# Four sets of masked keys on ScalarE, signalled in two pairs, behind an early table load

### What does this kernel compute?

```python
for i in range(2):
    Xn = layernorm(X, ln1_w[i], ln1_b[i])
    Q, K, V = Xn @ WQ[i], Xn @ WK[i], Xn @ WV[i]        # per head
    Q = Q * cosq + rotate_every_two(Q) * sinq
    K = K * cosk + rotate_every_two(K) * sink
    scores = einsum('bhsk,bhtk->bhst', Q, K) * Dm       # Dm: decay mask per head
    Y = groupnorm(scores @ V)
    Y = silu(Xn @ WG[i]) * Y @ WO[i] + X
    Yn = layernorm(Y, ln2_w[i], ln2_b[i])
    X = silu(Yn @ ffn_w1[i] + b1[i]) @ ffn_w2[i] + b2[i] + Y
```

### What does the change do?

ScalarE makes all four masked copies of the keys. It raises one semaphore after the first two and one after the last two, and TensorE waits for the second only ahead of the third of its four pairs of heads in chunk 0. VectorE's two copies go. A one-column Silu ahead of the copies puts the load of the gates' function table before the wait for the keys.

```diff
+                silu_of = sb("silu_of", [P, 1], tmp)
...
-                        def part_keys(n):            # on VectorE
-                            s = stream(n)
-                            dve.wait_ge(k_ready, n + 1)
-                            for h in (2, 3):
-                                last = nc.vector.tensor_scalar(k_part[s][:, h], k[s][:], col("quarter", h), None, ALU.mult)
-                            last.then_inc(k23_ready, 1)
...
-                                part_keys(f)
                                 decay_keys(f)
...
+                        def load_gates():
+                            nc.scalar.activation(silu_of[:], ones[:, 0:1], ACT.Silu)
...
                         def part_keys(n):            # on ScalarE
                             s = stream(n)
                             act.wait_ge(k_ready, n + 1)
-                            for h in (0, 1):
-                                last = nc.scalar.activation(k_part[s][:, h], k[s][:], ACT.Copy, scale=col("quarter", h))
-                            last.then_inc(k01_ready, 1)
+                            for heads2, ready in (((0, 1), k01_ready), ((2, 3), k23_ready)):
+                                for h in heads2:
+                                    last = nc.scalar.activation(k_part[s][:, h], k[s][:], ACT.Copy, scale=col("quarter", h))
+                                last.then_inc(ready, 1)
...
                             if f is not None:
+                                load_gates()
                                 part_keys(f)
                                 gates(f)
                                 values(f)
...
                         def score(n, c):             # on TensorE
                             if c == 0:
                                 pe.wait_ge(k01_ready, n + 1)
-                                pe.wait_ge(k23_ready, n + 1)
...
                             for h in (0, 4, 1, 5, 2, 6, 3, 7):
+                                if c == 0 and h == 2:
+                                    pe.wait_ge(k23_ready, n + 1)
```

### What did one profiled run look like?

How to read it: one execution, slowest core, us unless ns; L and a number is a source line. 1 busy time by engine, 2 the same in 40 slices (tenths; PEclk the granted TensorE clock), 3 DMA queues, 4 the chain that set the end, 5 groups by cost and what they waited for, 6 DMA issues and landing times. The chain is left out here.

```text
span 2138.2 us, 26299 instructions
## 1 busy us (share of the span) xinstructions
PE 1682.4 (79%) x9660; PEld 925.5 (43%) x9660; DVE 1664.1 (78%) x3023; ACT 1363.9 (64%) x1659; POOL 1233.3 (58%) x722
## 2 busy tenths in 40 slices
PE   3345899999999982899988998148999999999810
PEld 3122444444444430566666666124444444444300
DVE  4943899999999883778888886637999999999722
ACT  1114899999999880344443443038999999998810
POOL 2674677777887513433344333546677778775146
PEclk9767999999999986999999999569999999999865
DMA  3354323443333313000000000142244333334112
GB/s 161 138 211 143 103 77 132 138 130 103 123 99 95 127 45 99 19 10 7 7 21 16 9 9 11 33 144 89 84 138 138 118 114 108 107 102 127 46 46 77
DMA packets 51586, 187.25 MB, mean 88 GB/s; under 512 B 10593, under 2 KB 12161, under 8 KB 44674
## 3 DMA queue, kind: packets, MB, share of 16 engines
q0 software_dynamic: 42912, 156.31, 22.9%
q1 hardware_dynamic: 8546, 29.26, 3.6%
HBM read 144.60 MB, written 40.93 MB: 87 GB/s over the span
## 5 line engine op out<-in xcount | busy, mean ns | idle before, releaser
L1371 PE MATMUL psum<-basis_h_b,w_b 128*128 128x512 f16 x1140 | 321.6, 385 | 28.1 <-DVE basis_l_b L1133 27.2
L1371 PE MATMUL psum<-basis_h_a,w_a 128*128 128x512 f16 x1140 | 321.3, 384 | 28.2 <-DVE basis_l_a L1133 27.4
L1133 DVE TENSOR_TENSOR basis_l_b<-tbuf_b,basis_h_b 128x1024 f16<-128x1024 f32 (+1 forms) x220 | 254.5, 1165 | 0.0
L1133 DVE TENSOR_TENSOR basis_l_a<-tbuf_a,basis_h_a 128x1024 f16<-128x1024 f32 (+1 forms) x220 | 254.4, 1164 | 0.0
L209 POOL DMA_INDIRECT mw_b<-mw_d,w_row x38 | 217.6, 5726 | 27.0 <-PE psum L1371 19.4
L209 POOL DMA_INDIRECT mw_a<-mw_d,w_row x38 | 217.4, 5722 | 27.2 <-PE psum L1371 19.5
L1252 ACT ACTIVATE tbuf_a<-tbuf_a 128x1024 f32<-128x1024 f32 (+1 forms) x200 | 204.3, 1021 | 6.3
L1252 ACT ACTIVATE tbuf_b<-tbuf_b 128x1024 f32<-128x1024 f32 (+1 forms) x200 | 204.2, 1021 | 6.3
L1128 DVE CAST basis_h_a<-tbuf_a 128x1024 f16<-128x1024 f32 (+1 forms) x220 | 145.5, 661 | 74.6 <-ACT tbuf_a L1252 53.3
L1128 DVE CAST basis_h_b<-tbuf_b 128x1024 f16<-128x1024 f32 (+1 forms) x220 | 145.5, 661 | 57.3 <-ACT tbuf_b L1252 36.0
L1371 PEld LDWEIGHTS psum<-basis_h_b,w_b 128*128 128x128 f16 x1140 | 112.1, 99 | 169.0 <-issue 38.4
(11 more groups left out here) (378 smaller groups left out, 3831.9 us busy)
## 6 DMA issues: line engine op xcount, KB each, us to landing
w_raw<-in_w SPq DMA_DIRECT2D x8, 1024.0 KB, 12.0
w_d<-w_hl SPq DMA_DIRECT2D x8, 512.0 KB, 4.5
w_d<-w_hl SPq DMA_DIRECT2D x4, 1024.0 KB, 5.7
x_all<-in_x SPq DMA_DIRECT2D x1, 2048.0 KB, 8.1
mw_raw<-in_mw SPq DMA_DIRECT2D x2, 1024.0 KB, 15.0
mw_d<-mw_hl SPq DMA_DIRECT2D x2, 1024.0 KB, 5.0
out<-x_all SPq DMA_DIRECT2D x8, 256.0 KB, 2.1
rows_d<-route_rowbuf,slot POOLq DMA_INDIRECT x64
```

Source lines behind the costliest of these rows:

```text
L1133: nc.vector.tensor_tensor(basis_l[:, q % RB, at], tbuf[:, q % RT, at], basis_h[:, q % RB, at], ALU.subtract).then_inc(dve_low, 1)
L1371: last = nc.tensor.matmul(out, w(b), part(x, b), start=(start and n == 0), stop=(stop and n == 2))
```

### What were the times without the change?

| | before |
|---|---|
| median of 3 runs | 2139.0 us (2138.16 to 2140.68) |
| profiled execution, its span | 2139.97 us, 2138.2 us |
| mean granted TensorE clock | 0.91 |
| busy over the span: PE, DVE, ACT, POOL | 79%, 78%, 64%, 58% |
| scores' matmuls (operands q, k_part), first to last start | 861.3 to 1305.8 us |
| VectorE's `k_part`, x32 | 480 ns each |
| ScalarE's `k_part`, x32 | 716 ns each (median) |
| PE's wait for VectorE's `k_part` | 28.4 us in 16 waits |
| from 880 to 1280 us (14 jobs): VectorE's scores (big) after PE's outputs | 10.8 us in 9 waits |

### What was predicted before the run?

No engine alone was taken to bound the retention stage, but a chain from VectorE to TensorE and ScalarE and back. Gains of 3.6 and 0.9 us made 4.5 us off 2139.0: 2134.5 us, range 2129.0 to 2138.8.

### What happened to the run time?

Run time stayed within half a per cent, down by 0.33%.

| | before | after |
|---|---|---|
| median (8 runs each) | 2140.8 us (2137.63 to 2142.88) | 2133.61 us (2130.04 to 2136.75) |
| ratio, 95% interval | | 0.9967 (0.9956 to 0.9978): 7.2 us less |
| span of the profiled execution | 2138.2 us | 2132.8 us |
| mean granted TensorE clock | 0.91 | 0.912 |
| VectorE busy, ScalarE busy | 1664.1, 1363.9 us | 1651.9, 1384.9 us |

First the timeline of the changed kernel, TensorE, ScalarE, VectorE and GpSimd in the job that answers to the earlier trace rows (columns as there).

A forecast was written before the change was run, and what follows sets the result against it.

The forecast's parts named there:

- Half of the 0.7 us in 9 of 14 jobs, 3.6 us in all: Retention stage: key-value products start 0.7 us earlier; half is kept where VectorE waits for TensorE's outputs, 3.6 us.
- VectorE's freed 0.88 us, of which 0.1 to 0.2 us a job would stay: VectorE loses two copies, but the next norm's rows still wait for GpSimd's power; 0.15 us in other jobs, 0.9 in all.
- the power as long as before: GpSimd's power ahead of the next norm's rows: still 1.21 us, running from 1083.43 to 1084.64.
- The table load, hidden so that gates and values come 0.05 us later: ScalarE: the 1.28 us load moves into idle time before the keys; gates and values come about 0.05 us later.
- twice 1.33: ScalarE makes all four masked key sets in 2 x 1.33 us, done by about 1083.93.
- The other side: TensorE halted inside the scores runs at its slower pace, 2142 us: First scores take 1.64 instead of 1.16 us in every job: 7.7 us lost, 4.5 gained; slower by over 0.2%: chance 0.07.

### Why the prediction came out near, and where it was wrong

**The time.** 2134.5 us was forecast, 4.5 us less than 2139.0, with a range of 2129.0 to 2138.8; the kernel went from 2140.8 to 2133.61 us, 7.2 us less. The direction and the range held. The reason given for most of the gain did not.

**The main cause, which the sum did not have.** A job is the work of one batch and layer; 16 of them follow one another. Before the change TensorE paused 1.84 us ahead of each job's first scores, until the last masked keys were there (2.3 us in job 1; job 0 hardly paused). In some of jobs 1 to 15, five in one trace and six in another, its granted clock then fell to the lower level while it ran what stands behind the pause: the scores, the key-value products and the turn (a transpose) of the norm's rows. In one such job, job 8, they took 1.64, 1.65 and 1.05 us where others took 1.16, 0.94 and 0.60. A slow job lasted 1.1 to 1.9 us longer, and the same job differed with the clock alone: job 6 of the same kernel lasted 30.29 us in the trace where the clock averaged 0.84 over the 5 us around its first scores, and 28.93 us in the one where it stayed at 1.00. The change cuts the pause into one of 0.2 and one of 0.5 us, and in jobs 2 to 15 the clock stays at 1.00. Four jobs give 6.16 of the 8.20 us by which jobs 1 to 15 became shorter between the two traces. That the pause is the cause was shown by filling it: with four score products made once more in the pause, the real scores 0.09 us earlier than before, and nothing else altered, the kernel before fell from 2141.28 to 2135.88 us, and no job from 1 on was slow. The Trainium skill, page "TensorE: Matmul & The Clock Gate", section "HAM oscillation — how this bites in real kernels", tells of waits between groups of matmuls that bring the clock down time and again. The trace agrees that a wait can do so, with 0.50 over the 2.3 us of job 8 that follow its slow scores. The waits in that section are longer, some 3 to 5 us; here 1.84 us was enough in some jobs, and the measurement decides.

**"Half of the 0.7 us in 9 of 14 jobs, 3.6 us in all."** The step was that the key-value products would start 0.7 us sooner and that half of this would be kept where VectorE waits for TensorE's outputs. This step failed. The products did start sooner, by 0.54 us in a job with full clock (4.30 us after the keys' last step began, not 4.84), but an earlier start showed no worth. With the wait split in the kernel before, and no work moved, they came 0.33 us sooner (4.51 us); with ScalarE's four copies and VectorE's two made again for nobody, 0.49 us sooner (4.35 us). In both kernels jobs 2 and 3, which had full clock before as well, lasted 27.73 and 27.58 us as before, while the times fell to 2132.86 and 2134.24 us. The 9 waits of VectorE, 10.8 us in all, were of two kinds: 1.9 us in each of four slow jobs and 0.94 us in a fifth, and 0.55 us in each of the four others. After the change all nine are 0.54 to 0.57 us: in jobs with full clock the wait did not shrink, and in job 8 it went from 1.95 to 0.54 us, which is 1.41 of the 1.57 us that this job gained. The nearness of the sum was luck: four jobs with some 1.35 us of clock each make 5.4 us, and 3.6 us stood there for something else. The error was in the reading: the job that the sum was built on, with scores of 1.64 us and products of 1.65, was a slow one, and its rows were taken for the ordinary case although the job before it showed 1.16.

**VectorE's freed 0.88 us, of which 0.1 to 0.2 us a job would stay.** The size held, and the wait was rightly named: VectorE now waits for GpSimd's power (the factor of the norm), 9.4 us in the stage against 1.1 before, and the jobs with full clock are shorter by about 0.18 us. But with the power as long as before, as the prediction had it, the rows would have gained next to nothing: its end lay at 1084.64, and the rows began at 1084.68. What came back is that the power itself took 1.04 us, not 1.21, which the prediction did not have, so the size was met by luck. With the two copies made again into an unread buffer it took 1.21 us again and the 0.18 us were gone, at 2134.24 us, which can't be told from the changed kernel's time. The Trainium skill, page "SBUF — State Buffer", section "Who interferes with whom", says that VectorE and GpSimd share a pair of ports, which one instruction holds whole, and that VectorE's `tensor_scalar`, of which the masked copies were made, can be one that takes it. The two powers of 1.21 us beside such copies and the 1.04 us without them fit that; that it was the ports, no run shows.

**The table load, hidden so that gates and values come 0.05 us later.** Nearly right: the values began 0.2 us sooner, 3.67 us after the keys' last step began, not 3.87. Four copies take 2.56 us and not twice 1.33, and the gates start 0.09 us before the last copy ends. The prediction gave the load no worth of its own. With the load left behind the copies the changed kernel took 2161.24 us, 19 us more than before the change. Part of that is clock and part the later values; the five jobs that kept full clock were longer by 3.5 of 27.1 us, and how the rest divides stays open.

**The other side: TensorE halted inside the scores runs at its slower pace, 2142 us.** The pace was rightly seen as a risk of pauses, and put on the wrong kernel. It was the kernel before that paid it, and the halt of 0.5 us did not bring it on in jobs 2 to 15.

**What stays open.** Why one job lost its clock and another behind the same pause did not, no run shows. Job 1 was slow after the change too (0.77 over 5 us, behind pauses of 0.7 and 0.5 us), yet not behind the same pauses when VectorE's two copies were made again, nor behind 0.7 and 0.8 us when the wait alone was split. Job 0, with no other job beside it, is not explained by this: its clock was 0.50 over 5 us after the change and 0.83 before, but 0.50 also in the second trace of before. And four kernels that hold the gain lie too close for their medians to order them: the changed one at 2133.61 us, the one before with only the wait split at 2132.86, the changed one with VectorE's two copies made again for nobody at 2134.24, and the changed one with a single wait for all four copies at 2135.1.

### What carries over to other kernels?

Ahead of a sum, lay the same matmuls of several jobs side by side: equal instructions at 1.16 and 1.64 us were here the sign of two clocks, and the granted clock over short stretches said what to blame. Split a row of waits the same way: 10.8 us in 9 waits looked like one wait of 1.2 us, and was 1.9 us in some jobs and 0.55 us in others. A short pause of TensorE that repeats in every job may cost time behind it as well, here 1.1 to 1.9 us in a job where the clock fell, and a wait put later, so that part of the work can go first, can win that back without moving any work. Time freed on an engine that next waits for another engine is worth only what that wait does not take.

### What was not expected of the hardware?

Behind pauses of 1.84 us, with the clock at 1.00 up to the pause's end, it was lost in four of jobs 2 to 15 in one trace and in five in the other, not the same ones; with pauses of 1.52 us it was kept in all of jobs 2 to 15 of one trace; with three pauses a job, of 0.2, 0.5 and 1.68 us, it was lost in nine of them. A GpSimd power of 128x4 elements took 1.21 us beside two VectorE copies and 1.04 us beside a product read from PSUM. And with the table load behind ScalarE's copies and not ahead of them, the kernel took some 27 us more (2161.24 against 2133.61).
